# Adding each token's two expert rows on TensorE instead of GpSimd, and asking for block rows two blocks before their weights

## The edit

Two things. In the expert stage SyncE asks for the rows of block b+2 before it asks for the weights of block b; until now it asked for the rows of block b there. In the combine stage the sum on GpSimd is gone: TensorE multiplies both rows of each token by the identity into the same PSUM tile (`start` on the first, `stop` on the second), 16 matmuls for an image where there were 8 transposes, and the load buffer comes free when TensorE is done with it.

```diff
+        XS_AHEAD = 2
-        y_sum = [part(TOK) for _ in range(2)]
...
-            for b in range(BLOCKS):
-                e = sp.value_load(table_i[0:1, 0, b:b + 1], min_val=0, max_val=EXPERTS - 1)
+            def load_rows(b):
                 row = sp.value_load(table_i[0:1, 1, b:b + 1], min_val=0, max_val=XS_ROWS - SLOTS)
                 if b >= XS_BUFS:
                     sp.wait_ge(y_sent[(b - XS_BUFS) % YR_BUFS], ((b - XS_BUFS) // YR_BUFS + 1) * SUB * 16)
                 sp.dma_start(xs[b % XS_BUFS], xs_dram[bass.ds(row, SLOTS), :].rearrange("(p j) c -> p j c", j=SUB)
                              ).then_inc(xs_in[b % XS_BUFS], 16)
+
+            def load_weights(b):
+                e = sp.value_load(table_i[0:1, 0, b:b + 1], min_val=0, max_val=EXPERTS - 1)
                 if b >= W_BUFS:
                     sp.wait_ge(y_done, b - W_BUFS + 1)
                 sp.dma_start(w_buf[b % W_BUFS].bitcast(F32),
                              w_dram[bass.ds(e, 1), :, :].rearrange("e p c -> p (e c)")).then_inc(w_in[b % W_BUFS], 16)
+
+            for b in range(BLOCKS + XS_AHEAD):
+                if b < BLOCKS:
+                    load_rows(b)
+                if 0 <= b - XS_AHEAD:
+                    load_weights(b - XS_AHEAD)
...
-                    sp.wait_ge(summed, k - C_BUFS + 1)
+                    sp.wait_ge(sum_turned, k - C_BUFS + 1)
...
-            for k in range(IMAGES):
-                pool.wait_ge(pair_in[k % C_BUFS], (k // C_BUFS + 1) * 16)
-                if k >= 2:
-                    pool.wait_ge(sum_turned, k - 1)
-                pool.tensor_tensor(y_sum[k % 2].rearrange("p (t c) -> p t c", c=P), y_pair[k % C_BUFS][:, :, 0, :],
-                                   y_pair[k % C_BUFS][:, :, 1, :], ALU.add).then_inc(summed, 1)
...
-                pe.wait_ge(summed, k + 1)
+                pe.wait_ge(pair_in[k % C_BUFS], (k // C_BUFS + 1) * 16)
...
                 for t in range(TILES):
-                    mm = pe.transpose(ps[:, 2 * (k % 2) + t // 4, (t % 4) * P:(t % 4 + 1) * P],
-                                      y_sum[k % 2][:, t * P:(t + 1) * P], ident[:, :])
+                    for j in range(TOP):
+                        mm = pe.matmul(ps[:, 2 * (k % 2) + t // 4, (t % 4) * P:(t % 4 + 1) * P],
+                                       y_pair[k % C_BUFS][:, t, j, :], ident[:, :], start=(j == 0), stop=(j == TOP - 1))
                 mm.then_inc(sum_turned, 1)
```

More of the change, by code:

```diff
@@ L392, in build @@
         pair_in = [sem(f"pair_in{n}") for n in range(C_BUFS)]
-        summed = sem("summed")
         sum_turned = sem("sum_turned")
```

## What the kernel has to compute

```python
def _L1_ffn_ref(x, w1, b1, w2, b2, wg, bg):
    xf = x.reshape(-1, D)                    # 16384 tokens of 128
    logits = xf @ wg + bg                    # 8 experts
    top_vals, top_idx = jax.lax.top_k(logits, 2)
    gate_w = jax.nn.softmax(top_vals, axis=-1)
    combine = jnp.einsum('tke,tk->te', onehot, gate_w)
    h = jax.nn.relu(jnp.einsum('td,edf->etf', xf, w1) + b1[:, None, :])
    y = jnp.einsum('etf,efd->etd', h, w2) + b2[:, None, :]
    out = jnp.einsum('etd,te->td', y, combine)
...
t = t + _L1_ffn_ref(_ln_t(t), ...)
x = _from_tokens(t, x)                       # back to channels by positions
```

## The kernel as it stood

| what | value |
|---|---|
| median of three runs | 2653.4 us (2647.62 to 2653.43) |
| profiled execution: its own time, its span | 2655.36 us, 2653.6 us |
| busy over the span: PE, DVE, ACT, POOL | 84%, 71%, 55%, 43% |
| 0 to 2100 us: PE busy, granted clock | 1871.02 us, 0.98 |
| 2200 to 2300 us (expert stage): PE busy, POOL busy, granted clock, DMA share | 71.34 us, 61.26 us, 0.90, 0.60 |
| 2300 to 2400 us (expert stage): the same | 74.14 us, 59.90 us, 0.86, 0.56 |
| 2580 to 2620 us (combine stage): the same | 17.24 us, 19.89 us, 0.50, 1.07 |
| first and last step of the expert stage: `turn_block` of block 0, last scatter issued | 2107.77 us, 2570.53 us |
| first load of the combine stage | 2572.84 us |

### One profiled run, no edit

The page is one execution under the profiler, slowest core; times in us unless marked ns, Lnnn a source line. Parts: engine busy times, 40 slices in busy tenths (PEclk is TensorE's granted clock), DMA queues, the critical chain, the costliest instruction groups (busy, mean ns, idle before and its releaser), DMA issues.

```text
span 2653.6 us, 33093 instructions
## 1 busy us (share of the span) xinstructions
PE 2228.4 (84%) x11552; PEld 912.5 (34%) x11552; DVE 1894.9 (71%) x2547; ACT 1458.2 (55%) x2833; POOL 1132.1 (43%) x1248
## 2 busy tenths in 40 slices
PE   2499999999999999999999999999986277677744
PEld 1122332323233332323333233332322255555533
DVE  7598888888887888878788888887851455555532
ACT  1036766767666766766676677666664033333320
POOL 3612216163543516244452625442233456566654
PEclk9999999999999999999999999999998588888865
DMA  4422122331312223131213213121111366555549
GB/s 149 136 55 72 25 90 80 105 105 28 101 33 97 65 88 99 31 103 33 96 56 98 75 55 104 33 89 42 43 66 44 105 212 217 163 174 170 163 148 344
DMA packets 109926, 264.83 MB, mean 100 GB/s; under 512 B 23048, under 2 KB 40912, under 8 KB 103184
## 3 DMA queue, kind: packets, MB, share of 16 engines
q1 hardware_dynamic: 86448, 217.44, 26.4%
q0 software_dynamic: 17280, 35.95, 3.9%
q10 hardware_dynamic: 6032, 9.33, 1.0%
HBM read 154.63 MB, written 111.56 MB: 100 GB/s over the span
## 4 chain that ended last, share of the span: by engine, by line
PE 56%; ACT 11%; DVE 8%; issue 7%; POOL 6%; DMA 5%; another core or an unknown queue 4%; SPq 2%; ACTq 1%; POOLq 0%; DVEq 0%
PE ps L804 16%; PE ps L792 15%; PE ps L772 11%; ACT region L1048 8%; DVE row_max L1241 3%; DMA region<-xs_dram 3%; PE ps L749 2%; DMA region<-y_dram 2%; PE ps L757 1%; POOL norm_v L578 1%; PE ps L836 1%; PE ps L925 1%; POOL region L582 1%; POOL region L581 1%
## 5 line engine op out<-in xcount | busy, mean ns | idle before, releaser
L1241 DVE TENSOR_REDUCE row_max<-ps 128x1 f32<-128x1024 f32 x1024 | 1238.9, 1219 | 313.3 <-PE ps L772 250.6
L1048 ACT ACTIVATE region<-ps 128x512 f32<-128x512 f32 x2048 | 1113.3, 595 | 543.4 <-PE ps L792 475.2
L792 PE MATMUL ps<-big 99*128 99x512 bf16 x2048 | 669.2, 387 | 56.2 <-ACT region L1048 20.9
L772 PE MATMUL ps<-big 96*128 96x512 bf16 x2048 | 628.8, 389 | 8.3 <-DVE row_max L1241 6.9
L804 PE MATMUL ps<-region 128*32 128x512 f32 x4096 | 553.5, 613 | 0.7 <-ACT region L1048 0.7
L792 PEld LDWEIGHTS ps<-big 99*128 99x128 bf16 x2048 | 160.9, 98 | 720.0 <-ACT region L1048 617.4
L691 POOL DMA_INDIRECT y_dram<-region x284 | 271.9, 957 | 201.1 <-ACT region L1123 122.2
L629 POOL DMA_INDIRECT xs_dram<-region,slot x256 | 255.6, 998 | 81.3 <-issue 71.9
L772 PEld LDWEIGHTS ps<-big 96*128 96x128 bf16 x2048 | 199.4, 99 | 233.7 <-DVE row_max L1241 40.4
L570 POOL TENSOR_TENSOR norm_v<-norm 128x8 f32<-128x8 f32 x32 | 6.7, 209 | 635.6 <-DVE norm L1232 635.6
L1440 DVE TENSOR_TENSOR big<-ps,big 128x512 fp32r<-128x512 f32 x71 | 49.0, 690 | 177.2 <-ACT big L1109 107.3
(11 more groups left out here) (182 smaller groups left out, 2241.2 us busy)
## 6 DMA issues: line engine op xcount, KB each, us to landing
big<-w_dram SPq DMA_DIRECT2D x71, 514.0 KB
big<-q_rows SPq DMA_DIRECT2D x32, 768.0 KB, 5.7
big<-k_rows SPq DMA_DIRECT2D x32, 768.0 KB, 8.1
region<-xs_dram SPq DMA_DIRECT2D x71, 264.0 KB
region<-y_dram SPq DMA_DIRECT2D x16, 1024.0 KB, 9.9
region<-in_x SPq DMA_DIRECT2D x28, 512.0 KB, 7.6
q_rows<-q_parts SPq DMA_DIRECT2D x16, 768.0 KB
k_rows<-k_parts SPq DMA_DIRECT2D x16, 768.0 KB
```

The lines of the kernel that those rows point to most:

```text
L772: mm = pe.matmul(ps[:, M_BANK + 2 * (n % 2) + c, :], q_stack[k % 2][0:SHIFT_ROW, h, t * P:(t + 1) * P], k_stack[k % 2][0:SHIFT_ROW, h, c * ...
L792: pe.matmul(ps[:, E_BANK + i, :], k_stack[k % 2][:, h, t * P:(t + 1) * P], q_stack[k % 2][:, h, c * BANK:(c + 1) * BANK], start=True, stop ...
L1048: act.activation(probs[:, u % 2, 2 * p + i, :], ps[:, E_BANK + i, :], ACT.Exp, scale=DH ** -0.5).then_inc(exp_done, 1)
L1241: dve.tensor_reduce(row_max[:, n:n + 1], ps[:, at:at + 2, :], AX.XY, ALU.max).then_inc(max_done, 1)
```

## Measured

Run time stayed within half a per cent, up by 0.25%.

The change makes no useful difference. It was timed at 2655.06 us (median of 20 runs, 2647.05 to 2664.65) beside 2647.38 us for the kernel before on the same chip (20 runs, 2639.70 to 2657.06); the ratio is 1.0025, with a 95% interval of 1.0013 to 1.0038, so it is some 7 us slower. The profiled execution has a span of 2654.9 us.

A forecast was written before the change was run, and what follows sets the result against it. With row waits gone, GpSimd's scatters were to bound the expert stage. 2653.4 - 50 (expert stage) + 3 (first weights) + 1 (load buffer freed later) = 2607 us, in 2578 to 2638.

The forecast's parts named there:

- Asked for two blocks earlier, the rows should be there: Expert stage: early row loads remove TensorE's waits for rows between blocks, about 87 of 121.3 us; 34.7 before block 0 stay.
- The loop of output, weights, rows and turn: Expert stage: a block's output leaves, SyncE asks for weights, then rows, which arrive some 3.1 us later, just before their turn.
- Four scatters at 0.96 + 0.30 us make 359 us, so up to 94 us of GpSimd's idle time can be won: Expert stage, 71 blocks: GpSimd becomes the limit; of its 118.1 us idle behind ScalarE, 23.6 before its first block stay.
- the 50 us put into the sum: Expert stage: the gain taken from at most 94 us, since unnamed waits, the weights' round trip and held-up weights remain.
- ScalarE's 70.6 us of unnamed waits aren't touched: Expert stage: ScalarE's waits for something the profile can't name, 70.6 us, stay as they are under the change.
- The first weights come about 3 us later: Start of the expert stage: first weights are asked for behind three row loads, not one, costing about 3 us once.
- The combine stage hardly moves, 8 more products of the same kind, and a buffer held 1.6 us longer costs 1 or 2 us: Combine stage: DMA engines are full (1.07); 2.34 us of sum leave, products at 1.97 us for eight come in.
- The strongest way to a slower kernel: Expert stage: row loads waiting for scatters hold back weights, clock falls; 2671 us at a quarter microsecond per block; slower 0.05.

## Afterwards

### Why the prediction was wrong

It forecast 2607 us, 46 us faster than before, in a range of 2578 to 2638; the kernel takes 2655.06 us beside 2647.38, 1.0025 times as long as before (1.0013 to 1.0038).

**The main cause: the expert stage goes at the pace of GpSimd's scatters, at about 1.57 us each for as long as there are four in a block, and not at the pace of the row loads, whose waits the change took away.** The 284 scatters take up nearly the whole stage of some 452 us: 448 us from the first to the last before the change, and 445 us after. With one plain store for each block in place of the scatters the kernel took 2574.79 us with the old order of loads and 2492.01 us with rows asked for early: the early loads are worth 83 us, but only where there are no scatters. With scatters the row loads alone gave a ratio of 1.0003 (0.9985 to 1.0021). With three scatters for a block, the rest of it going out with a plain store, a block took 5.13 us instead of 6.31. What made the kernel slower is the second half of the change: the sum on TensorE alone gave a ratio of 1.003 (1.0012 to 1.0048).

Point by point:

- "Asked for two blocks earlier, the rows should be there": right. TensorE's waits for rows fell from 121.3 us to 34.0 us, all but 0.6 of it before block 0. The loop of output, weights, rows and turn is real as well; without scatters it sets 5.50 us for a block.
- "Four scatters at 0.96 + 0.30 us make 359 us, so up to 94 us of GpSimd's idle time can be won": this is the step that failed. 1.26 us is the distance of two scatters within a burst of 8 or 12. After eight it mostly idles 3.0 us and after twelve 4.2, waiting for ScalarE, which after a burst of twelve mostly goes on 2.1 to 2.3 us after the last scatter has ended, up to 8 us after the record of the product that it waits for. That idle time goes with the scatters: with four for a block their average was 1.56 to 1.58 us with rows early or late and with three or five output buffers. At 1.57 us the 284 scatters make 446 us, about what they took before the change, so of the 94 us, and of the 50 us put into the sum, nothing was to be won.
- "ScalarE's 70.6 us of unnamed waits aren't touched": wrong, and this was the visible sign. They grew to 136.4 us as TensorE's waits for rows between blocks went. With plain stores in place of the scatters there were none, under either order of loads. A wait that the profile can't name was taken as a fixed sum, when it came with the limit itself.
- "The first weights come about 3 us later": right in kind. From the first turn to the first product it was 3.2 us before and 5.1 us after (2107.77 to 2110.95, 2104.02 to 2109.12), 1.9 us more.
- "The combine stage hardly moves, 8 more products of the same kind, and a buffer held 1.6 us longer costs 1 or 2 us": the mechanism was right, the cost was not. With the sum alone on TensorE the combine stage took 88.3 us; in the whole change it took 85.9 instead of 80.8. The buffer is held for the 3.84 us of the 16 products instead of the 2.34 us of GpSimd's sum, 1.5 us longer and so nearly as forecast, but by luck: a product of two float32 tiles is not a transpose, and 16 take 3.84 us near the full clock, where eight transposes took 1.97 us at half of it. What was missed is that the delay comes back each time a buffer is filled again. 13 of the 16 loads wait for one of three buffers, so an estimate is 13 x 1.5 / 3 = 6.5 us, beside the 5.1 us (whole change) and 7.5 us (sum alone) measured. Loads are asked for later, and the DMA share falls from 1.07 to 0.94. With a fourth load buffer the stage took 81.5 us with the same products, so the loss came through the late release of the buffers, and TensorE's time for an image did not limit the stage by itself.
- The strongest way to a slower kernel, loads of weights held up behind rows that wait for a scatter, did not decide it. In the trace after the change SyncE waits 32.3 us for scatters ahead of a row load, 11 times, and TensorE 53.3 us for weights; but the stage did not get longer, and without scatters the same order of loads was the faster one.

On what the Trainium skill says: the page "DMA: Bandwidth & Descriptors", section "Anatomy of one DMA — SWDGE (gpsimd) path", gives a fixed cost of about 2 us for a DMA issued by GpSimd, and says of descriptor generation that "You can emit a lot of descriptors before the incremental cost shows up". The first agrees here: the last scatter is issued at 2566.68 us and the load that waits for all of them at 2568.99, 2.3 us later. On the second the trace decides nothing: GpSimd's 3.0 and 4.2 us of idle time come after rows of eight or twelve scatters, but no run shows whether descriptors are the cause. The page "TensorE: Matmul & The Clock Gate", section "Terms", calls the transpose mode "4× faster for FP32"; the trace agrees in direction only: at the full clock four transposes took 0.60 us and, near it, 16 products 3.84 us, 1.6 times as much for one tile. Part of the 0.60 us is a start that stands once for each group: at half the clock four took 1.06 us and eight 1.97, which makes an estimate of 0.11 us for one more transpose at full clock, and the product's 0.24 us about twice as much.

What stays open: why the other engines go on late while GpSimd issues scatters. The runs show that it goes with the scatters. They don't tell the work of issuing them from the scattered writes, since the plain stores took both away. The writes don't pile up behind the scatters, though: the last scatter of one burst of twelve was issued at 2307.16 us, and from 2309.3 to 2312 us the DMA engines moved nothing, while ScalarE went on only at 2310.33.

### What to carry to other kernels

The distance of two instructions in a timeline is not their cost in the long run: divide the time of the whole stage by their number, and if the quotient stays the same where the rest of the stage changes, suspect that engine of being the limit even though it shows idle time. Before a wait is priced, look at what else waits; an unnamed wait of several microseconds that recurs (here every two or three blocks) may be the limit, and a run that takes the suspect away tells. When work moves to an engine that is idle, count how much longer it holds its input buffer, times the number of times the buffers are filled again, and try one more buffer if the DMA engines were full before.

### What the runs showed of the hardware that was not expected

- Scatters of 128 rows of 512 bytes are issued 1.26 us apart, mostly in bursts of 8 or 12, but average 1.56 to 1.58 us over 284 in all five kernels with four of them for a block.
- During a burst ScalarE and VectorE start 4 to 8 us after the record of the product that they wait for, and after a burst of twelve ScalarE mostly goes on 2.1 to 2.3 us after the last scatter has ended. In the kernels without scatters there was no unnamed wait in the expert stage.
- TensorE's granted clock in the combine stage (2580 to 2620 us) was 0.50, which is 1.2 GHz, when it turned eight tiles for an image (busy 17.24 of 40 us), and 0.91 when it made 16 products (busy 32.17 of 40 us).
